# A routed two-layer transformer on one core: tokens sent to an expert list by scatter, results scattered in the loop, the second layer's norm by batches, its two attention halves overlapped

## The chip, the core and the metric

One NeuronCore of a Trainium2 chip: TensorE (PE, with its weight loads PEld), VectorE (DVE), ScalarE (ACT), GpSimd (POOL) and SyncE (SP), which run their own instruction streams and meet at semaphores. The metric is the device time of one execution in microseconds. Data is mostly float32.

## What is computed

Two layers on x of shape 4 x 512 x 128. Each has a modulated attention and a modulated expert block; this is the part around the change.

```python
x = x + ga * attn0(layernorm(x) * (1 + ca) + sa)
h = layernorm(x) * (1 + cb) + sb
# layer 0 experts: 14, top 1, hidden 256, gelu, weighted by the router's probability
x = x + gb * (sel * weights)
# layer 1: causal linear attention, 16 heads of 8
h = layernorm(x) * (1 + ca) + sa
q = (elu(q) + 1 + 1e-4) / sqrt(8);  k = elu(k) + 1 + 1e-4
out = num / den          # running sums of k v and of k along the sequence
x = x + ga * (layernorm(out @ Wout.T + bout) * gamma + beta)
# layer 1 experts: 8, top 1, hidden 512, gated by a sigmoid
```

## The kernel before

The 2048 tokens lie as 16 blocks of 128 rows, four blocks to a batch (`NT = 16`, `CT = 4`, `B = 4`). The first attention fills most of the time and runs on all engines in an order written out by hand. Its result is normed and modulated (`modulate`), and `router` gives each token an expert and a position `pos` in a list sorted by expert, padded so that a tile of 128 rows has one expert: at most `T0 = 29` tiles. TensorE inverts this map with one-hot matrices, which gives `tok_of`: the token of each list row.

First experts (`n = 0`). SyncE stores the modulated rows to `x_rows` in DRAM, then loads each tile's expert weights into a ring of ten slots (`load`); from the eleventh on a load waits for the result ten tiles back. GpSimd gathers the 29 tiles from `x_rows` by `tok_of` (L476, into the buffer that the trace calls `rel_v`), one indirect transfer each. `tile_products` on TensorE takes a tile through `turn` (transpose, L1402), `hidden` (L1414) and `result` (L1424). ScalarE applies gelu (L1114), VectorE copies the turned tile (`ready`, L887) and adds the second bias (`keep`, L903) into a ring of eight rows blocks `y_row`. ScalarE stores each to `y_list` in DRAM (L1125). When all are stored, GpSimd gathers 16 blocks from `y_list` by `pos` (L499), and `combine` weights and adds them (L870, L875) and takes statistics, batch by batch. The second experts (`n = 1`) work otherwise: GpSimd alternates a gather with a scatter of results by `tok_to` into `y_tok` (L485), and at the end SyncE loads `y_tok` in four pieces (L431).

Then `norm(2)` runs over all 16 blocks: aggregation (L546), standard deviation on ScalarE (L1020), normalisation (L554). TensorE transposes four batches (L1193), ScalarE scales them to `h_all` (L1029), TensorE makes the values (L1364), VectorE adds their bias into `v_one` (L931).

The linear attention is a hardware loop of two turns on each of four engines, each turn two batches, eight steps `s` (batch `u = s % 2`, block `c = s // 2`). A turn begins with four projections into four banks (L1489); VectorE takes the minimum of each with zero (L952), ScalarE the exponential (L1158), VectorE the maximum with the shifted projection and a constant (L955, L958, L960). TensorE transposes k (`turn0`, `turn1`), and in a step makes weights (L1483), output (L1504, L1513), the state product (L1519) and the output's transposes (`t{s}`, L1193); VectorE masks (L978) and normalises (`normalize`, L967 to L971). Each engine counts its steps on one semaphore; `nth` gives the count to wait for from the tables `PE1`, `DVE1`, `ACT1`, `POOL1`, and inside the loop it holds the loop register, so that a wait has a register instruction ahead of it. `v_cur` is a copy of the turn's values, since the loop reads them at fixed places.

Of the kernel before, what the change touches and what calls it, by code (L numbers as in the profile page):

```python
# [34 lines left out]
P = 128  # L35
# [21 lines left out]
XS = 8  # L57
YS = 8
# [29 lines left out]
def slot_of(g):  # L88
# [6 lines left out]
PE1 = (QK + ["turn0", "turn1", "a0"]  # L95
       + [e for s in STEPS for e in [f"out{s}"] + ([f"sum{s}"] if s // 2 < CT - 1 else []) + ([f"a{s + 1}"] if s + 1 in STEPS else []) + [f"t{s}"]])
AT_STEPS = [[f"den{s}", f"rden{s}", f"at{s}"] for s in STEPS]
DVE1 = (["v", "zero"] + [f"min{w}" for w in QK] + [f"{e}{w}" for w in QK for e in ("max", "fin")]
        + [e for s in STEPS for e in [f"m{n}_{s}" for n in range(3)] + (AT_STEPS[s - 1] if s else [])
           + ([f"state{s}"] if s // 2 < CT - 1 else [])] + AT_STEPS[-1])  # L100
ACT1 = [f"exp{w}" for w in QK] + ["ktok0", "ktok1"] + [e for s in STEPS for e in (f"raw{s}", f"out{s}")]
POOL1 = ["q0", "q1"] + [e for s in STEPS for e in [f"m{s}"] + ([f"q{s + 2}"] if s + 2 in STEPS else [])]
# [9 lines left out]
def nth(steps, name, turn=0):  # L112

    return turn * len(steps) + steps.index(name) + 1
# [7 lines left out]
def adaln_kernel(nc: bass.Bass, t: dict, out: bass.AP):  # L122
    with ExitStack() as ctx:
# [75 lines left out]
        pos = sb("pos", [P, NT], mybir.dt.uint32)  # L199
        tok_of = sb("tok_of", [P, TMAX], mybir.dt.uint32)  # L200
# [4 lines left out]
        bqk1 = sb("bqk1", [P, 2])  # L205
        den = sb("den", [P, 2, H])
# [44 lines left out]
        v_cur = later[:, n_one:n_one + 2 * CT * H * VW].rearrange("p (u c h f) -> p u c h f", u=2, c=CT, f=VW)  # L251

        state = later[:, n_one + 2 * CT * H * VW:n_one + 2 * CT * H * VW + 2 * H * 32].rearrange("p (u h f) -> p u h f", u=2, f=32)
# [23 lines left out]
        y_list = nc.dram_tensor("results_by_expert", [T0 * P, D], F32).ap()  # L277
# [11 lines left out]
        s_put, s_store = sem("tokens_stored"), sem("stored")  # L289
        s_got = [[sem(f"results{n}_{c}_loaded") for c in range(B)] for n in range(2)]  # L290
# [6 lines left out]
        ln_mv, ln_std, ln_norm, ln_turn, ln_h = sem("mean_var_ready"), sem("std_ready"), sem("norm_ready"), sem("norm_turned"), sem("h_ready")  # L297
        v_proj, v_done = sem("values_projected"), sem("values_ready")
# [41 lines left out]
        def lanes_of_prep(i):  # L340

            return 0 if i < HQ else 1 + (i - NPREP) // HQ

# [10 lines left out]
        def _(sp):  # L354
# [38 lines left out]
            spread_queries(0)  # L393
            for lb in range(1, NLB):
                spread_queries(lb)
                move_relative(lb - 1)
# [6 lines left out]
            for n, (E, F, T, before) in enumerate(MOE):  # L403
# [13 lines left out]
                for c in range(B):  # L417
# [9 lines left out]
                if n:  # L427
                    for u in range(YS):
                        sp.wait_ge(s_yrow[n][u], 16 * len(range(u, T, YS)))
                    for c in range(B):  # L430
                        sp.dma_start(x_norm[:, CT * c:CT * c + CT, :],  # L431
                                     y_tok[L * c:L * c + L, :].rearrange("(c p) d -> p c d", p=P)).then_inc(s_got[1][c], 16)
# [7 lines left out]
        def _(pool):  # L440
            x = B * HQ
            shape = [P, x, QG, H4]
            for k in range(NG):
# [24 lines left out]
            def exchange(n):  # L468
# [3 lines left out]
                def gather(j):  # L472

                    if j >= XS:
                        pool.wait_ge(s_xrow[j % XS], 16 * uses((XS, XS), n, j - XS))
                    pool.indirect_dma_start(out=x_row[n][:, j, :], out_offset=None, in_=x_rows,  # L476
# [1139 lines left out]
```

## Time and profile before

| | us |
|---|---|
| median of 3 runs (882.87 to 887.28) | 886.02 |
| the profiled execution's own time | 886.8 |
| its span, first to last instruction | 885.0 |
| PE busy (share of the span) | 714.8 (81%) |
| DVE busy | 543.1 (61%) |
| ACT busy | 401.2 (45%) |
| POOL busy | 281.2 (32%) |

The profile is of one execution, so sums are made against 886.8 and 885.0. Shares of busy time are means over stages with different limits: PE is near 100% through the first attention and stands still around the routers. In the page's forty slices the mean granted TensorE clock is 0.8 or more in the first 23 and between 0.5 and 1.0 in those behind. The part that the change touches lies between about 545 and 739 us.

### The profile page before, as it was taken

To read this page: it belongs to the slowest core of one execution; us is meant where nothing else is said; L and a number is where in the kernel's file an instruction comes from. 1 tells how busy PE (TensorE), PEld (TensorE's weight loads), DVE (VectorE), ACT (ScalarE), POOL (GpSimd) and SP (SyncE) were. 2 spreads that over 40 slices of the span, in tenths; PEclk is the share of its full clock that TensorE was granted. 3 is DMA by queue.
4 is the path that set the end of the run, shared out by engine and by line. 5 is a ranking of instruction groups with operands and counts; after the bars stand their busy time and mean duration, and the time that the engine had idled before them with its cause. 6 is when DMAs were issued, how large, how long until landed. Compare 5 with 4: busy or idle time off the path is not lost.

```text
span 885.0 us, 22213 instructions
## 1 busy us (share of the span) xinstructions
PE 714.8 (81%) x8869; PEld 508.1 (57%) x8869; DVE 543.1 (61%) x1273; ACT 401.2 (45%) x951; POOL 281.2 (32%) x260
## 2 busy tenths in 40 slices
PE   4789999999999999999999852781379696517992
PEld 2356666666666666666666641661246365517992
DVE  5646666657666676666766587233566666762554
ACT  3736666656656555666566321341222322203441
POOL 0033333333333333333332000745225251005741
PEclk9989999999999999999999975896589899657996
DMA  8300003000030100303000220781000003108753
GB/s 317 99 7 2 1 3 97 11 18 1 3 96 2 26 2 3 97 2 91 2 3 2 89 104 5 192 140 48 16 1 2 0 0 120 48 14 269 239 156 107
DMA packets 35582, 53.94 MB, mean 61 GB/s; under 512 B 8304, under 2 KB 26736, under 8 KB 35104
## 3 DMA queue, kind: packets, MB, share of 16 engines
q1 hardware_dynamic: 27824, 43.99, 16.5%
q0 software_dynamic: 2912, 5.97, 3.3%
q10 hardware_dynamic: 4752, 2.64, 1.0%
q8 instruction: 69, 1.13, 0.5%
q14 instruction: 25, 0.20, 0.1%
HBM read 36.60 MB, written 7.60 MB: 50 GB/s over the span
## 4 chain that ended last, share of the span: by engine, by line
PE 69%; DVE 14%; DMA 5%; POOL 5%; issue 4%; ACT 2%; SPq 1%; DVEq 0%; ACTq 0%; POOLq 0%
PE banks L1193 16%; PE banks L1252 13%; PE banks L1259 7%; PE banks L1307 6%; PE banks L1288 6%; POOL rel_v L476 3%; PE banks L1414 3%; PE banks L1411 2%; PE banks L1424 2%; PE banks L1483 2%; PE banks L1513 2%; PE banks L1504 2%; PE banks L1226 2%; DMA rel_v<-tokens,tok_of 2%; POOL x_norm L499 2%
## 5 line engine op out<-in xcount | busy, mean ns | idle before, releaser
L656 DVE TENSOR_REDUCE neg_max<-banks 128x1 f32<-128x512 f32 x256 | 175.5, 686 | 151.8 <-PE banks L1259 151.5
L1060 ACT ACTIVATE probs<-banks,neg_max 128x512 f32<-128x512 f32 x256 | 176.1, 688 | 168.8 <-DVE neg_max L656 168.8
L454 POOL TENSOR_TENSOR qst<-q,cst_h 128x512 f16<-128x512 f16 x64 | 66.5, 1039 | 284.1 <-PE banks L1259 279.7
L1193 PE MATMUL banks<-cst,probs 128*128 128x128 f32 x1024 | 137.4, 273 | 6.2 <-DVE ring L651 3.3
L1252 PE MATMUL banks<-rel_k,q2st 128*128 128x512 f16 x512 | 133.6, 384 | 8.4 <-POOL q2st L458 8.4
L1193 PEld LDWEIGHTS banks<-cst,probs 128*128 128x128 f32 x1024 | 119.3, 141 | 36.0 <-issue 9.6
L458 POOL TENSOR_TENSOR q2st<-q,cst_h 128x512 f16<-128x512 f16 x64 | 87.8, 1372 | 18.8 <-DMA q<-q 18.8
L476 POOL DMA_INDIRECT rel_v<-tokens,tok_of x52 | 49.7, 956 | 136.5 <-DVE tok_of L857 62.4
L651 DVE COPY ring<-banks 128x512 f32<-128x512 f32 x128 | 87.1, 681 | 1.9 <-PE banks L1193 1.8
L1067 ACT COPY ring<-banks 128x512 f32<-128x512 f32 x128 | 74.2, 580 | 12.4 <-PE banks L1193 12.4
L1259 PE MATMUL banks<-k,qst 128*32 128x512 f16 x1024 | 78.8, 385 | 0.0
L1288 PE MATMUL banks<-ring,rel_v 128*16 128x128 f32 x2048 | 78.1, 273 | 0.3 <-DVE ring L651 0.3
L1252 PEld LDWEIGHTS banks<-rel_k,q2st 128*128 128x128 f16 x512 | 39.7, 98 | 66.8 <-issue 36.0
L1193 PE MATMUL banks<-cst,x_norm 128*128 128x128 f32 x96 | 23.6, 407 | 62.3 <-DVE x_norm L554 38.5
L1288 PEld LDWEIGHTS banks<-ring,rel_v 128*16 128x16 f32 x2048 | 54.4, 97 | 28.7 <-issue 0.9
L1307 PE MATMUL banks<-ring,v_all 128*32 128x128 f32 x2048 | 67.0, 273 | 0.0
L1307 PEld LDWEIGHTS banks<-ring,v_all 128*32 128x32 f32 x2048 | 56.7, 110 | 0.5 <-issue 0.3
L1193 PEld LDWEIGHTS banks<-cst,x_norm 128*128 128x128 f32 x96 | 17.0, 214 | 67.2 <-DVE x_norm L554 40.7
L1060 ACT ACTIVATION_READ_ACCUMULATOR probs<-banks,neg_max 128x1 f32 x256 | 49.6, 194 | 0.0
L1414 PE MATMUL banks<-k,ring 128*128 128x128 f32 x300 | 45.0, 287 | 0.5 <-DVE k L887 0.3
L893 DVE SCALAR_TENSOR_TENSOR q<-banks,ring,q 128x128 f32<-128x128 f32 x92 | 25.9, 345 | 31.6 <-ACT q L1117 31.6
L1117 ACT ACTIVATE q<-banks,ring 128x128 f32<-128x128 f32 x92 | 26.3, 368 | 34.0 <-PE banks L1414 34.0
(200 smaller groups left out, 982.2 us busy)
## 6 DMA issues: line engine op xcount, KB each, us to landing
ring<-in_experts_dram SPq DMA_DIRECT2D x23, 516.0 KB
q<-q SPq DMA_DIRECT2D x32, 256.0 KB
ring<-in_experts_dram SPq DMA_DIRECT2D x29, 129.0 KB
rel_v<-in_rel_v_dram SPq DMA_DIRECT2D x1, 3584.0 KB, 16.1
tokens<-x_norm SPq DMA_DIRECT2D x8, 256.0 KB, 2.3
rel_v<-in_w_dram SPq DMA_DIRECT2D x1, 2048.0 KB, 7.6
results_by_expert<-k ACTq DMA_DIRECT2D x29, 64.0 KB, 4.2
ring<-in_w_dram SPq DMA_DIRECT2D x1, 1792.0 KB, 6.8
```

The source lines that it names most:

```text
L458: pool.tensor_tensor(q2st[:, u], q2[:, lb % 2, :, :, lanes].rearrange("p h x l -> p x l h"), bc(m_query.unsqueeze(1).unsqueeze(3), shape), ...
L476: pool.indirect_dma_start(out=x_row[n][:, j, :], out_offset=None, in_=x_rows, in_offset=bass.IndirectOffsetOnAxis(ap=tok_of[:, j:j + 1], a ...
L651: dve.tensor_copy(p_t[:, slot_of(group_at(s)), :, b, :], W[2 + k % 2].rearrange("p (c m) -> p c m", c=CT)).then_inc(kept_dve, 1)
L656: dve.tensor_reduce(neg_max[:, n % 4:n % 4 + 1], scores_bank(n), AX.X, ALU.max, negate=True).then_inc(max_ready, 1)
L1060: act.activation(probs[:, n % 4, :], scores_bank(n), ACT.Exp, bias=neg_max[:, n % 4:n % 4 + 1], accum_out=row_sum[:, b, g:g + 1]).then_inc ...
L1067: act.copy(p_t[:, slot_of(group_at(s)), :, b, :], W[2 + k % 2].rearrange("p (c m) -> p c m", c=CT)).then_inc(kept_act, 1)
L1193: ins = pe.transpose(dst[:, P * c:P * c + P], src(c), ident[:, :])
L1252: pe.matmul(scores_bank(n), q2st[:, u, HQ * b:HQ * b + HQ].rearrange("p q l h -> p (q l h)"), rel_k[:, half, XW - L - QG * g:XW - QG * g], ...
L1259: ins = pe.matmul(scores_bank(n)[32 * q:32 * q + 32, :], qst[:, s % 2, HQ * b + q].rearrange("p l h -> p (l h)"), k4[:, b, q, :], start=Fa ...
L1288: ins = pe.matmul(W[7][32 * pair:32 * pair + 2 * DK, P * (g % UG):P * (g % UG) + P], rel_v[:, y:y + 2, :].rearrange("p y d -> p (y d)"), c ...
L1307: ins = pe.matmul(W[4][32 * q:32 * q + 32, P * b:P * b + P], v_all[:, CT * b + c, 32 * q:32 * q + 32], p_t[:, lo:lo + UG, c, b, 32 * q:32 ...
L1414: ins = pe.matmul(W[2 * (j % 2)][:, P * f:P * f + P], w1[:, u, P * f:P * f + P], xT[:, j % 2, :], start=True, stop=True)
```

## The change

Six edits, all between the first router and the end of the linear attention.

1. The first experts' rows are no longer stored by token and gathered: once `pos` exists, GpSimd scatters the 16 blocks of `x_norm` to `x_list` in DRAM. SyncE cleared that list with zeros early in the first attention, and loads it back in four parts (tiles 0 to 1, 2 to 7, 8 to 15, 16 to 28) behind its first ten expert loads.
2. GpSimd scatters each tile's results by token inside the loop, as the second experts did; SyncE then loads them in four pieces. ScalarE's stores and the 16 gathers by `pos` go.
3. The norm behind the first experts goes batch by batch on VectorE, ScalarE and TensorE, with value products and their bias additions in between.
4. The two turns of the linear attention are written out instead of looped; the second turn's projections follow the first turn's last output, ahead of its last transposes.
5. The negative part of the features comes from ScalarE (relu of the negated projection), which then takes exp of its negation; VectorE's minima go.
6. `v_one` is read directly; the copy `v_cur` goes.

```diff
+PARTS = (0, 2, 8, 16, T0)
+for _k in HALVES:
+    PE1 += [(_k, e) for e in ("turn0", "turn1", "a0")]
...
+        PE1 += [(_k, f"a{_s + 1}")] if _s + 1 in STEPS else ahead(_k, QK)
+        PE1 += [(_k, f"t{_s}")]
...
+            sp.dma_start(x_list.rearrange("(j p) d -> p j d", p=P), bc(zeros[:, :].unsqueeze(1), [P, T0, D])).then_inc(s_empty, 16)
...
+                if n == 0:
+                    sp.wait_ge(s_sent, 16 * NT)
+                    for i, (lo, hi) in enumerate(zip(PARTS, PARTS[1:])):
+                        sp.dma_start(x_row[0][:, lo:hi, :], x_list[P * lo:P * hi, :].rearrange("(j p) d -> p j d", p=P)).then_inc(s_part[i], 16)
...
+                    for c in range(NT):
+                        pool.indirect_dma_start(out=x_list, out_offset=bass.IndirectOffsetOnAxis(ap=pos[:, c:c + 1], axis=0),
+                                                in_=x_norm[:, c, :], in_offset=None).then_inc(s_sent, 16)
+                    pool.wait_ge(r_tok, 1)
+                    for j in range(T):
+                        scatter(j)
-                for j in range(T):
-                    gather(j)
-                for u in range(YS):
-                    pool.wait_ge(s_yrow[n][u], 16 * len(range(u, T, YS)))
-                for c in range(NT):
-                    pool.indirect_dma_start(out=x_norm[:, c, :], out_offset=None, in_=y_list,
...
+            def batch_norm(c):
+                four = slice(CT * c, CT * c + CT)
+                stats_of(x_tok, c)
...
                     if n == 0:
                         dve.wait_ge(x_added, c + 1)
-                        stats_of(x_tok, c)
+                        batch_norm(c)
+                        if c:
+                            keep_values(c - 1)
...
-            norm(2, x_tok, True)
...
-                for i, w in enumerate(QK):
-                    pe(w)
-                    j = R_BQKV + i % 2
-                    done(dve.tensor_scalar(feat[:, i, :], W[i], vec[:, j:j + 1], 0.0, ALU.add, ALU.min))
...
-                    act.wait_ge(v1, nth(DVE1, f"min{w}", k))
-                    done(act.activation(feat[:, i, :], feat[:, i, :], ACT.Exp))
+                    act.wait_ge(p1, nth(PE1, w, k))
+                    done(act.activation(feat[:, i, :], W[i], ACT.Relu, scale=-1.0, bias=bqk_less[:, i % 2:i % 2 + 1]))
+                    act.wait_ge(a1, nth(ACT1, f"below{w}", k))
+                    done(act.activation(feat[:, i, :], feat[:, i, :], ACT.Exp, scale=-1.0))
```

GpSimd's own stream at the first experts, before and after. `rel_v` is the buffer of gathered tiles, `k` holds the result rows, L476 and L499 are gathers, L525 and L517 scatters.

```order
L466 MEMSET k 128x256
L476 DMA rel_v<-tokens,tok_of 128x128 x29
L499 DMA x_norm<-results_by_expert,pos 128x128 x16
L505 UNCONDITIONAL_BRANCH
L505 ISA
L512 TENSOR_TENSOR ring<-q,cst_h 128x512
```

```order
L501 MEMSET k 128x256
L525 DMA tokens_by_expert<-x_norm,pos 3712x128 x16
L517 DMA results_by_token<-k,tok_to 6144x128 x29
L549 TENSOR_TENSOR ring<-q,cst_h 128x512 x2
L556 TENSOR_TENSOR ring<-ring,cst 128x512
```

The 16 transfers stand ahead of the 29 now instead of behind them, and the loop's branch is gone.

ScalarE's stream from the first experts' last tile to the attention's features, before and after (L1020 and L1200 are the square roots, L1029 and L1202 the scaled copies to `h_all`).

```order
L1125 DMA results_by_expert<-k 128x128 x3
L1020 ACT_TABLE_LOAD
L1020 ACTIVATE std<-mean_var,cst 128x16
L1029 ACTIVATE h_all<-banks,modx 128x512 x4
L1152 UNCONDITIONAL_BRANCH
L1152 ISA
L1158 ACT_TABLE_LOAD
L1158 ACTIVATE q<-q 128x512
```

```order
L1200 ACTIVATE std<-mean_var,cst 128x4
L1202 ACTIVATE h_all<-banks,modx 128x512
L1209 ACTIVATE q<-banks,bqk_less 128x512
L1211 ACT_TABLE_LOAD
L1211 ACTIVATE q<-q 128x512
L1209 ACTIVATE q<-banks,bqk_less 128x512
L1211 ACTIVATE q<-q 128x512
```

The table load for exp stood ahead of all feature work; now it stands behind the first relu (L1209).

TensorE's stream around the seam of the two halves, before (the end of the turn, where the loop branches back to L1489) and after. L1513 and L1572 are output products, L1193 and L1246 transposes, L1489 and L1543 projections.

```order
L1513 MATMUL banks<-ring,rel_v 9x128 x4
L1472 REGISTER_ALU
L1193 MATMUL banks<-cst,q 128x128 x4
L1469 REGISTER_ALU
L1467 REGISTER_ALU
L1467 COMPARE_AND_BRANCH
```

```order
L1572 MATMUL banks<-ring,rel_v 9x128 x16
L1543 MATMUL banks<-h_all,wT 128x512 x4
L1246 MATMUL banks<-cst,q 128x128 x12
L1536 MATMUL banks<-ring,q 128x512 x4
```

The projections moved ahead of the last step's transposes, which now run together with the next turn's two sets for k (x12).

## Rows read from the trace of the kernel before

**Rows 1.** Chain of waits, 540 to 660 us: start us, length us, what

```profile
552.78 1.16 POOL rel_v L476
...
586.71 9.18 DMA rel_v<-tokens,tok_of
...
604.74 0.94 POOL x_norm L499
...
624.43 2.51 DMA x_norm<-results_by_expert,pos
...
637.90 5.08 PE banks L1364 x24
```

**Rows 2.** Stages: length; busy PE, PEld, DVE, ACT, POOL; granted clock; DMA share; GB/s

```profile
562.00:588.00 26.00, 24.40 (x177) 21.16 (x178) 9.61 (x40) 11.89 (x38) 19.60 (x22) 1.00 0.85 191
...
632.00:645.00 13.00, 10.15 (x48) 8.62 (x48) 7.67 (x33) 4.40 (x5) 0.00 (x0) 0.60 0.00 0
```

**Rows 3.** Timeline, end of the first router: start us, length us, engine, line, operation

```profile
544.69 0.17 DVE L838 CAST pos<-pos_f 128x16 uint32<-128x16 f32 x1
...
551.74 0.18 DVE L857 TENSOR_SCALAR tok_of<-banks 128x32 uint32<-128x32 f32 x1
```

**Rows 4.** Timeline, first expert loop: transposes of tiles 0, 23, 28, and first result

```profile
555.90 0.45 PE L1402 MATMUL banks<-cst,rel_v 128*128 128x128 f32 x1 [5.16 <-DMA rel_v<-tokens,tok_of]
...
561.62 0.29 DVE L903 TENSOR_TENSOR k<-banks,ring 128x128 f32<-128x128 f32 x1 [2.44 <-issue]
...
587.25 0.33 PE L1402 MATMUL banks<-cst,rel_v 128*128 128x128 f32 x1
...
597.11 0.32 PE L1402 MATMUL banks<-cst,rel_v 128*128 128x128 f32 x1
```

**Rows 5.** Timeline, end of the second expert loop: last scatter, loads, first use

```profile
870.91 0.97 POOL L485 DMA_INDIRECT results_by_token<-k,tok_to  x1 [0.57 <-DVE k L903]
...
873.29 2.03 SPq L431 DMA_DIRECT2D x_norm<-results_by_token  x4
...
876.13 0.90 DVE L872 TENSOR_TENSOR x_norm<-x_norm,ring 128x128 f32<-128x128 f32 x4 [5.50 <-DMA x_norm<-results_by_token]
```

**Rows 6.** Issues of the page: operation, count, median us from issue to landing

```profile
results_by_token<-k,tok_to POOLq DMA_INDIRECT x23, 4.0
```

**Rows 7.** Timeline, last batch weighted and summed, then the norm and the value additions

```profile
626.97 1.14 DVE L870 SCALAR_TENSOR_TENSOR x_norm<-x_norm,r_w,ring 128x128 f32<-128x128 f32 x4 [2.75 <-DMA x_norm<-results_by_expert,pos]
...
629.77 1.17 DVE L546 BATCH_NORM_AGGREGATE mean_var<-stats 128x2 f32<-128x6 f32 x16
...
631.68 4.19 DVE L554 TENSOR_SCALAR x_norm<-q,mean_var,rstd 128x128 f32<-128x128 f32 x16
...
640.01 0.89 DVE L931 TENSOR_TENSOR rel_v<-banks,brow 128x128 f32<-128x128 f32 x4 [3.69 <-PE banks L1364]
```

**Rows 8.** Timeline, projections and features of both attention halves

```profile
637.87 1.28 ACT L1158 ACT_TABLE_LOAD   x1
...
645.04 3.69 PE L1489 MATMUL banks<-h_all,wT 128*128 x8 [1.18 <-DVE rel_v L931]
...
649.56 0.63 ACT L1158 ACTIVATE q<-q 128x512 f32<-128x512 f32 x1 [0.17 <-DVE q L952]
...
654.35 1.11 PE L1193 MATMUL banks<-cst,q 128*128 128x128 f32 x4 [1.87 <-DVE q L960]
...
687.85 1.22 PE L1513 MATMUL banks<-ring,rel_v 128*9 128x128 f32 x32
...
689.78 0.66 PE L1193 MATMUL banks<-cst,q 128*128 128x128 f32 x4 [0.71 <-ACT q L1167]
...
691.09 0.29 DVE L971 TENSOR_TENSOR x_norm<-banks,rden 128x128 f32 x1 [0.15 <-DVE rden L969]
...
696.39 0.74 DVE L955 SCALAR_TENSOR_TENSOR q<-banks,bqk,q 128x512 f32<-128x512 f32 x1
```

**Rows 9.** Timeline, one attention step: weight load of the state product

```profile
668.71 0.30 PEld L1519 LDWEIGHTS banks<-rel_v,q 128*128 128x128 f32 x2 [0.22 <-issue]
```

More of the change, by code:

```diff
@@ L94, with in_turn, ahead @@
 STEPS = range(2 * CT)
[L95 to L102, printed above, removed]
+HALVES = range(B // 2)
+def in_turn(steps):
+    return [(k, e) for k in HALVES for e in steps(k)]
+def ahead(k, names):
+    return [(k + 1, e) for e in names] if k + 1 in HALVES else []
+PE1 = [(0, w) for w in QK]
+DVE1 = [(0, "zero")]
+for _k in HALVES:
+    PE1 += [(_k, e) for e in ("turn0", "turn1", "a0")]
+    DVE1 += [(_k, f"{e}{w}") for w in QK for e in ("max", "fin")]
+    for _s in STEPS:
+        PE1 += [(_k, f"out{_s}")] + ([(_k, f"sum{_s}")] if _s // 2 < CT - 1 else [])
+        PE1 += [(_k, f"a{_s + 1}")] if _s + 1 in STEPS else ahead(_k, QK)
+        PE1 += [(_k, f"t{_s}")]
+        DVE1 += [(_k, f"m{n}_{_s}") for n in range(3)] + ([(_k, f"{e}{_s - 1}") for e in ("den", "rden", "at")] if _s else [])
+        DVE1 += [(_k, f"state{_s}")] if _s // 2 < CT - 1 else []
+    DVE1 += ahead(_k, ["zero"]) + [(_k, f"{e}{STEPS[-1]}") for e in ("den", "rden", "at")]
+ACT1 = in_turn(lambda k: [f"{e}{w}" for w in QK for e in ("below", "exp")] + ["ktok0", "ktok1"] + [e for s in STEPS for e in (f"raw{s}", f"out{s}")])
+POOL1 = in_turn(lambda k: ["q0", "q1"] + [e for s in STEPS for e in [f"m{s}"] + ([f"q{s + 2}"] if s + 2 in STEPS else [])])
 CST = {}
@@ L112, in nth @@
 def nth(steps, name, turn=0):
[L114 removed]
+    return steps.index((turn, name)) + 1
 def cut(i, n=1):
@@ L494, in exchange, with scatter @@
[L494 to L500 removed]
+                def scatter(j):
+                    pool.wait_ge(y_ready, before + j + 1)
+                    pool.indirect_dma_start(out=y_tok, out_offset=bass.IndirectOffsetOnAxis(ap=tok_to[:, j:j + 1], axis=0),
+                                            in_=y_row[:, j % YS, :], in_offset=None).then_inc(s_yrow[n][j % YS], 16)
@@ L502, in _ @@
+                pool.wait_ge(s_put, 16 * B)
+                pool.wait_ge(r_tok, 2)
+                for j in range(T + XS):
+                    if j < T:
+                        gather(j)
+                    if j >= XS:
+                        scatter(j - XS)
             exchange(0)
-            with pool.Fori(0, B // 2) as k:
+            for k in HALVES:
                 def blocks(s):
@@ L1461, in _ @@
             tile_products(0)
-            turn_norm(2)
-            values_of(1)
-            pe.wait_ge(v_done, 1)
-            with pe.Fori(0, B // 2) as k:
+            for c in range(B):
+                pe.wait_ge(ln_norm, c + 1)
+                turn4(W[c], lambda i: x_norm[:, CT * c + i, :], ln_turn)
+                pe.wait_ge(ln_h, 2 * B + c + 1)
+                for i in range(CT):
+                    ins = pe.matmul(W[4 + c][:, P * i:P * i + P], h_all[:, c, P * i:P * i + P], wT[:, 6, :], start=True, stop=True)
+                ins.then_inc(v_proj, 1)
+            for k in HALVES:
                 def dv(name):
```

160 lines of the change are left out of this document (87 added, 73 removed).

## The prediction

> **What bounds the kernel now.** I read the chain of waits first. Through the first attention it is TensorE's work, which the change leaves alone but for a clearing transfer and two tiny instructions. From 552.8 to 627 us it is GpSimd and its queue [rows 1]: 29 gathers, the landing of the late ones (that of 586.71 is 9.18 us on the way), then 16 more gathers whose last lands at 626.94. Then come VectorE's norm, the transposes and value projections, and 16 linear-attention steps. The stage table shows what is short in each [rows 2]: in the tile loop the DMA engines are 85% busy beside a TensorE busy for 24.4 of 26 us, and from 632 to 645 us TensorE runs at a mean granted clock of 0.60, near the lower of its levels of 1.2 and 2.4 GHz. So I follow one path: the tile loop's entry, its pace, its exit, the norm, two halves of attention. Times below are in the profiled run (span 885.0 us, time 886.8).
>
> **Entry of the tile loop: later.** Before, the first gather starts 0.86 us after the list is written, at 552.78, and tile 0 is transposed at 555.90 [rows 1, 3, 4]. After, GpSimd scatters 16 blocks of x to their places, and may begin when the positions exist, at 544.86 [rows 3]; with the same 0.86 that is 545.7. The 16 gathers of the same size take (624.43 - 604.74) / 15 = 1.31 us each [rows 1], so the last scatter is issued at 545.7 + 15 x 1.31 = 565.4. A scatter lands 2.4 us after its issue on a quiet queue [rows 5] and 4.0 in the median beside weight loads [rows 6]; I take 2.9, between the two, since only SyncE's first ten expert loads run beside them: 568.3. SyncE stands in that wait with its remaining 19 expert loads behind it; ten tiles' weights are already there, so nobody misses them. Its first list part takes about 2.7 us, against 2.84 from issue to first use for a block twice as long [rows 5]: tile 0 is transposed at 571.0, **15.1 us later than before**.
>
> **The loop.** All tiles are then there within some microseconds, and no tile waits for its gather. In its place the 29 scatters of results run at GpSimd's 1.31 us. TensorE's own pace from tile 0 to tile 23 was (587.25 - 555.90) / 23 = 1.36 us, some waits for gathers included [rows 4]. I take 1.31. The first result came 6.0 us after the first transpose [rows 4]; the second tile need not wait for a gather now, so I take 5.3. The last scatter is issued at 571.0 + 5.3 + 0.3 + 28 x 1.31 = 613.3.
>
> **Exit.** Scatter issued to SyncE's four loads 2.4 us, to VectorE's first use 2.84 [rows 5]: results reach VectorE at **618.5**. Before, the four batches of gathers came in one after the other, the last at 626.97 [rows 7]. The loads wait for all eight ring places, so the four batches come together.
>
> **Norm by batches.** VectorE now does per batch: weighting, sum and statistics 2.8 us (626.97 to 629.77), aggregation about 0.35, the trip to ScalarE and reciprocal 0.74, and four normalisations 4.19 / 4 = 1.05 [rows 7]: 4.95. Two value additions of 0.92 [rows 7] stand ahead of the fourth norm. The chain is 4 x 4.95 + 2 x 0.92 = 21.6 us and, batches having arrived together, nearly all of it is on the path: 640.1. Then one batch's transposes, ScalarE's copy and the signals: before, from the last normalisation (631.68 + 4.19) to the value products (637.90) 2.03 [rows 1, 7]; then its value products, 5.08 / 3 = 1.7 [rows 1]. The q and k projections start at **643.9, before at 645.04 [rows 8]: -1.2**. So the parts almost cancel: the loop is entered 15.1 later, the results are complete 8.5 earlier than the last gather was, and the chain from there to the projections is 25.4 us instead of 18.1.
>
> **Features, first half.** Before, projection start to the second k transposition took 654.35 - 645.04 = 9.3 us [rows 8]. Now ScalarE does relu and exp for each of four: exp 0.63 from SBUF, relu between that and the 0.74 of VectorE's pass over the same PSUM bank [rows 8]; I take 0.7, and 0.13 for the two waits: 1.46. TensorE comes out of short bursts; between 632 and 645 us its mean granted clock was 0.60 [rows 2], and four transposes take 1.11 us out of such a stretch and 0.66 inside the loop [rows 8]. So I take the first projection at the 1.2 GHz level, twice 3.69 / 4 = 1.85. The function table's load (1.28 [rows 8]) ran in idle time before; the order now has it between the first relu and the first exp, on the path. Sum: 1.85 + 0.1 + 4 x 1.46 + 1.28 + VectorE's last two instructions, 0.74 and one about 0.45, 1.2 = 10.3: **+1.0**, if the projections were warm +0.1. On this price the Trainium skill, "ScalarE: Activation LUTs", section "Table sets: the hidden batching unit", says that cheap functions such as relu are in every set, so none is loaded for the relu, which the order confirms; it prices a switch at about 2.7 us, by which the sum would be 1.4 higher, but the trace's 1.28 decides.
>
> **Features, second half.** Projections now follow the eighth output step, at 687.85 + 1.22 = 689.07 [rows 8], and end 3.7 later, 692.8. Behind them stand the eighth step's transposes, and behind those VectorE's last normalisation, together 1.6 before (689.78 to 691.09 + 0.29) [rows 8]: with two signals VectorE starts the features at 694.5, not 696.39 [rows 8]: **-1.9**. ScalarE's exps are ahead of it by then (690.1 + 4 x 1.46 = 695.9). Removed with no effect: the copy of values, the minima on VectorE.
>
> **Loops written out.** TensorE's register step ahead of each wait goes. The trace shows 0.22 us of issue ahead of the state product in a step [rows 9]; whether the register step is in it no row tells. Per step 0 to 0.22, over 14 steps 0 to 3.1; most waits end on data, so I take 0.8: **-0.8**, and 0.2 at the loops' end.
>
> **Elsewhere, at nothing:** clearing the list (29 x 64 KB, behind the first query spreads on SyncE, where attention needs nothing from that queue for the next lanes; if it delayed them, the stationary operands would come late by the transfer's own length, once), one more VectorE instruction at the start, ScalarE's result stores (ScalarE waits for TensorE in each tile).
>
> **Sum:** -1.2 + 1.0 - 1.9 - 0.8 - 0.2 = -3.1: span 881.9, time 883.7 against the profiled run's 886.8. The median of the runs, 886.0, is 0.8 lower, so it goes to 882.9; I say **883**.
>
> **Rivals.**
> *Faster: the loop flows and the waits pay.* Pace (586.71 - 552.78) / 27 = 1.26, as the gathers had it [rows 1], landing at 2.4, the full 3.1 at the written-out waits: 882.9 - 1.4 - 0.5 - 2.3 = 878.7. For it: TensorE no longer waits for gathers; against: GpSimd's 1.31, and that most waits end on data.
> *Slower: the scatters' queue sets the pace.* It is the queue whose gather of 586.71 took 9.18 us [rows 1], and the last five tiles before came at (597.11 - 587.25) / 5 = 1.97 us [rows 4]. If scatters beside the 19 later expert loads go at 1.97, the ring of eight fills and each costs 0.66 more: 19 x 0.66 = +12.5, 895.4. It turns the result to slower from 1.58 us per scatter on (28 x 0.27 = 7.5, from 882.9 past 890.4). For it: DMA engines at 85% [rows 2]. Against: a tile moves 64 KB less (one transfer each way goes), and in the second expert stage the same scatters, each beside a gather and a larger weight load, landed in 4.0 us in the median [rows 6]. The Trainium skill, "DMA: Bandwidth & Descriptors", section "Rules for kernel authors", says that spreading transfers over issuing engines buys no bandwidth, as all share 16 engines; by it only the 64 KB less per tile would count, against this rival; no run here has shown it yet.
> *It does not do what it says:* the turns of the halves overlap, but the last normalisation still gates VectorE; the -1.9 goes too if VectorE's start is no earlier, and of the waits nothing is left: -1.2 + 1.0 - 0.2 = -0.4, 885.6.
>
> **How the numbers follow.** A run of this kernel tells about 0.5% (4.4 us) from no change, so "same" is 881.6 to 890.4. Forecast with its small neighbours, 0.36; it does not do what it says, 0.10; faster, 0.36, most of it just beyond the bound; slower by the queue, 0.18. So faster 0.36, same 0.46, slower 0.18. The bounds of entry (-1 to +1.5), loop pace (-1.7 to +1.7), features (-1 to +1) and waits (-2.3 to +0.8) give 877 to 888; one more microsecond for a mild lag of the queue: 877 to 889, with the heavy lag left out.
>
> **What would show it.** Tile 0 transposed near 571, last result scatter near 613, results at VectorE near 618.5, projections near 644, second features 694.5 minus what was won. Wrong entry: scatters landing after 570. Wrong loop: VectorE or TensorE waiting on results' ring places. Wrong features: a wait named ScalarE ahead of the second half's maxima.

## The result, and the profile after

The changed kernel takes 881.19 us in the median of 17 runs (878.21 to 883.64); the kernel before, run beside it on the same chip, 884.46 (882.17 to 888.66). The ratio is 0.9959 with an interval of 0.9945 to 0.9973: 0.41% or 3.6 us faster, inside the 0.5% that the prediction called "same". (As a time, 881.19 lies 0.4 us under the lower bound of 881.6, which was reckoned from a median of 886.0.) Its profiled execution took 879.93 us, its span is 878.1 us. The spans of the two profiled executions differ by 6.9 us (885.0 and 878.1), the medians by 3.3: steps summed over this pair overstate the change about twofold, and single terms of one microsecond rest on the rows, not on the totals.

The exchange first, from the timeline of the kernel after (start us, length us, engine, line, operation; in brackets the idle time before it and what ended it):

```profile
544.23 0.17 DVE L877 CAST pos<-pos_f 128x16 uint32<-128x16 f32 x1
...
545.28 1.15 POOL L525 DMA_INDIRECT tokens_by_expert<-x_norm,pos  x1 [55.55 <-DVE pos L877]
...
546.72 0.74 DVE L884 TENSOR_TENSOR q<-q,cst 128x512 f16<-128x512 f32 x1
...
546.74 0.96 POOL L525 DMA_INDIRECT tokens_by_expert<-x_norm,pos  x1 [0.30 <-issue]
...
547.39 2.28 DVE L885 TENSOR_TENSOR q<-lane,lane_row 128x2048 f16<-128x2048 f16 x1
...
548.01 2.50 POOL L525 DMA_INDIRECT tokens_by_expert<-x_norm,pos  x1 [0.30 <-issue]
...
566.07 0.97 POOL L525 DMA_INDIRECT tokens_by_expert<-x_norm,pos  x1 [0.30 <-issue]
...
570.57 0.45 PE L1451 MATMUL banks<-cst,rel_v 128*128 128x128 f32 x1 [20.23 <-DMA rel_v<-tokens_by_expert]
...
576.69 0.97 POOL L517 DMA_INDIRECT results_by_token<-k,tok_to  x1 [9.66 <-DVE k L966]
...
612.28 0.97 POOL L517 DMA_INDIRECT results_by_token<-k,tok_to  x1 [0.30 <-issue]
...
617.50 1.14 DVE L931 SCALAR_TENSOR_TENSOR x_norm<-x_norm,r_w,ring 128x128 f32<-128x128 f32 x4 [6.11 <-DMA x_norm<-results_by_token]
```

The 16 scatters into the list run from 545.28 to 566.07 and tile 0 is transposed at 570.57, against 555.90 before [rows 4]. The results' 29 scatters follow each other at (612.28 - 576.69) / 28 = 1.27 us. At 617.50 all four batches of results are there; before, the last came at 626.97 [rows 7]. The third scatter alone took 2.50 us, not 0.97; that comes back below. Then norm, projections, and the two halves of attention, from the same timeline:

```profile
637.21 1.11 DVE L911 TENSOR_SCALAR x_norm<-q,mean_var,rstd 128x128 f32<-128x128 f32 x4
...
642.23 5.42 PE L1543 MATMUL banks<-h_all,wT 128*128 128x512 f32 x8
...
644.18 0.69 ACT L1209 ACTIVATE q<-banks,bqk_less 128x512 f32<-128x512 f32 x1 [3.88 <-PE banks L1543]
...
644.89 1.28 ACT L1211 ACT_TABLE_LOAD   x1
...
646.18 0.63 ACT L1211 ACTIVATE q<-q 128x512 f32<-128x512 f32 x1
...
651.88 0.66 PE L1246 MATMUL banks<-cst,q 128*128 128x128 f32 x4 [1.87 <-DVE q L1013]
...
684.67 1.22 PE L1572 MATMUL banks<-ring,rel_v 128*9 128x128 f32 x32
...
685.82 3.70 PE L1543 MATMUL banks<-h_all,wT 128*128 128x512 f32 x8
...
695.60 1.12 PE L1246 MATMUL banks<-cst,q 128*128 128x128 f32 x4 [1.87 <-DVE q L1013]
...
732.51 1.97 PE L1246 MATMUL banks<-cst,x_norm 128*128 128x128 f32 x16 [0.88 <-DVE x_norm L1024]
```

The fourth norm ends at 638.32, the projections start at 642.23 (before 645.04 [rows 8]) and, for most of their time at the lower of TensorE's levels, take 5.42 us for what took 3.69. The table load stands between the first relu and the first exponential.

Of the kernel before, the second half's projections and its second k turn (the second transposition of k, `turn1`, behind which a half's steps begin):

```profile
691.98 3.70 PE L1489 MATMUL banks<-h_all,wT 128*128 x8 [1.55 <-DVE x_norm L971]
...
701.28 1.11 PE L1193 MATMUL banks<-cst,q 128*128 128x128 f32 x4 [1.86 <-DVE q L960]
```

Against the prediction, in the pair of profiles (the transposes at the end of attention stood at 738.98 before; the prediction's 0.8 for the loops is divided evenly over the halves, its 0.2 for their end is in the last row):

| stretch | before | after | difference | predicted |
|---|---|---|---|---|
| to the start of the projections | 645.04 | 642.23 | -2.8 | -1.2 |
| features, first half: start to second k turn | 9.31 | 9.65 | +0.3 | +1.0 |
| first half's steps, to the end of its eighth output | 34.72 | 34.01 | -0.7 | about -0.4 |
| eighth output to the second half's second k turn | 12.21 | 9.71 | -2.5 | -1.9 |
| second half's steps, to the transposes after attention | 37.70 | 36.91 | -0.8 | about -0.6 |
| sum | | | -6.5 | -3.1 |

### The profile page after: what moved, and what is told of

Same layout as the page of the kernel before. It is cut to its first block, busy times and chain, and to the rows that moved or that the text cites. A ratio compares the mean times of both kernels' runs of the same rounds, so it can differ in the third digit from the quotient of the medians.

```text
span 878.1 us, 21871 instructions
## 1 busy us (share of the span) xinstructions
PE 717.5 (82%) x8869; PEld 510.2 (58%) x8869; DVE 536.7 (61%) x1267; ACT 405.1 (46%) x961; POOL 282.9 (32%) x261
## 3 DMA queue, kind: packets, MB, share of 16 engines
q8 instruction: 72, 1.18, 0.6%
## 4 chain that ended last, share of the span: by engine, by line
PE 72%; DVE 14%; DMA 5%; issue 2%; POOL 2%; ACT 2%; SPq 1%; DVEq 0%; ACTq 0%; POOLq 0%
PE banks L1246 15%; PE banks L1305 13%; PE banks L1312 8%; PE banks L1360 6%; PE banks L1341 6%; PE banks L1463 4%; PE banks L1473 4%; PE banks L1460 2%; PE banks L1536 2%; PE banks L1572 2%; PE banks L1279 2%; PE banks L1561 2%; POOL tokens_by_expert L525 2%; DVE stats L575 1%; DMA q<-q 1%
## 5 line engine op out<-in xcount | busy, mean ns | idle before, releaser
L1246 PE MATMUL banks<-cst,probs 128*128 128x128 f32 x1024 | 137.1, 273 | 4.7 <-DVE ring L689 3.3
L1246 PEld LDWEIGHTS banks<-cst,probs 128*128 128x128 f32 x1024 | 119.3, 141 | 34.3 <-issue 7.9
L517 POOL DMA_INDIRECT results_by_token<-k,tok_to x52 | 50.6, 973 | 43.9 <-DVE k L966 35.3
L1246 PE MATMUL banks<-cst,x_norm 128*128 128x128 f32 x96 | 23.8, 405 | 46.2 <-DVE x_norm L811 17.6
L1246 PEld LDWEIGHTS banks<-cst,x_norm 128*128 128x128 f32 x96 | 16.8, 212 | 51.1 <-DVE x_norm L811 18.9
L511 POOL DMA_INDIRECT rel_v<-tokens,tok_of x23 | 22.1, 962 | 65.1 <-DVE tok_to L898 58.4
```

Of the source, the lines that this page charges most:

```text
L1246: ins = pe.transpose(dst[:, P * c:P * c + P], src(c), ident[:, :])
```

## Experiments

Each was timed against the kernel before on the same chip; ratios are to that kernel. The changed kernel stands at 0.9959.

### The expert stage taken back

```diff
-                    for c in range(NT):
-                        pool.indirect_dma_start(out=x_list, out_offset=bass.IndirectOffsetOnAxis(ap=pos[:, c:c + 1], axis=0),
-                                                in_=x_norm[:, c, :], in_offset=None).then_inc(s_sent, 16)
...
+                for j in range(T):
+                    gather(j)
+                for u in range(YS):
+                    pool.wait_ge(s_yrow[n][u], 16 * len(range(u, T, YS)))
+                for c in range(NT):
+                    pool.indirect_dma_start(out=x_norm[:, c, :], out_offset=None, in_=y_list,
+                                            in_offset=bass.IndirectOffsetOnAxis(ap=pos[:, c:c + 1], axis=0)).then_inc(s_got[0][c // CT], 16)
```

> Edit: the first expert stage as in the kernel before (tokens gathered by list, results stored by ScalarE and gathered in 16 blocks at the end), all else of the change kept: norm by batches, written-out loops, overlapped turns, relu on ScalarE. Theory (the scatter into the list gives up what the batches could have won): the four batches arrive about 5.3 us apart again, the last near 627, and VectorE's 5.0 us per batch (plus 0.9 of value additions) runs under the gathers of the next; the fourth norm ends near 633.2 instead of 638.3, the q and k projections start near 637.1 instead of 642.2, so 5 us under the changed kernel and 12 under the kernel before: about 872 us, ratio to before 0.987. Rival (the scatters are what gained): it loses the exchange's gain and stands at 884 or above, ratio 1.000. Second rival (GpSimd's gathers and VectorE's norm hold each other up, as the third scatter did that took 2.50 us beside a 2.28 us VectorE instruction): gathers of 1.31 us become up to 2.5, and the time is 880 to 884.

Measured: 875.77 us, ratio 0.9896 (0.9877 to 0.9916). The change's other parts with the old exchange are 0.6% faster than the whole change. Its timeline:

```profile
612.66 1.14 DVE L919 SCALAR_TENSOR_TENSOR x_norm<-x_norm,r_w,ring 128x128 f32<-128x128 f32 x4 [9.40 <-DMA x_norm<-results_by_expert,pos]
...
613.83 0.69 DVE L924 TENSOR_TENSOR q<-q,x_norm 128x512 f32<-128x512 f32 x1
...
613.90 1.44 POOL L523 DMA_INDIRECT x_norm<-results_by_expert,pos  x1 [0.30 <-issue]
...
626.09 0.94 POOL L523 DMA_INDIRECT x_norm<-results_by_expert,pos  x1 [0.30 <-issue]
...
629.42 1.13 DVE L919 SCALAR_TENSOR_TENSOR x_norm<-x_norm,r_w,ring 128x128 f32<-128x128 f32 x4
...
638.20 4.19 PE L1536 MATMUL banks<-h_all,wT 128*128 128x512 f32 x8
```

The first batch is weighted at 612.66, the fourth at 629.42; three batches' norms run under the gathers, and the projections start at 638.20, 4.0 us ahead of the changed kernel's. So the norm does hide where batches trickle in. It won less than expected, 0.9896 and not 0.987, and the interval leaves 0.987 out: the projections came 1.1 us later than the 637.1 expected, mostly because the fourth batch waited for VectorE and not for its gathers (below); the rest of the 3.8 us between 872 and the median has no row. With scatters nothing trickles in, because SyncE loads results only when all 29 scatters have landed; whether a batch could be loaded sooner was not tried.

### The exchange alone

```diff
+                if n == 0:
+                    sp.wait_ge(s_sent, 16 * NT)
+                    for i, (lo, hi) in enumerate(zip(PARTS, PARTS[1:])):
+                        sp.dma_start(x_row[0][:, lo:hi, :], x_list[P * lo:P * hi, :].rearrange("(j p) d -> p j d", p=P)).then_inc(s_part[i], 16)
```

> Edit: the kernel before with the first expert stage's exchange alone changed (tokens scattered to a cleared list, loaded in four parts, results scattered in the loop); norm over all 16 blocks, loops, minima and projections as before. Theory: tile 0 near 571, results at VectorE near 618 in all four batches at once; four weighted sums with statistics then take 4 x 2.8 = 11.2 us on the path that the gathers hid before, so the aggregation starts near 629.2, before at 629.77: -0.5, about 884 us, ratio 0.999. Rival (results complete 9 us earlier are worth 9 us): 876, ratio 0.990. Rival (entry 15 us later is not made up): 890 or more.

Measured: 884.3 us, ratio 1.0004 (0.9986 to 1.0022).

```profile
618.55 1.14 DVE L906 SCALAR_TENSOR_TENSOR x_norm<-x_norm,r_w,ring 128x128 f32<-128x128 f32 x4 [6.26 <-DMA x_norm<-results_by_token]
...
629.37 1.17 DVE L559 BATCH_NORM_AGGREGATE mean_var<-stats 128x2 f32<-128x6 f32 x16
```

Results stand at VectorE at 618.55, 8.4 us earlier than the last batch before, and the aggregation starts at 629.37 instead of 629.77 [rows 7]: the 10.8 us of weighted sums and statistics, which ran between the gathers' landings before, are now in one row. The exchange alone is worth nothing, to within 0.2%.

### The norm over all blocks at once

```diff
-                        batch_norm(c)
-                        if c:
-                            keep_values(c - 1)
+                        stats_of(x_tok, c)
...
-            keep_values(B - 1)
+            norm(2, x_tok, True)
+            for c in range(B):
+                keep_values(c)
```

> Edit: the changed kernel with the second norm over all 16 blocks at once again (statistics per batch, then one aggregation, one root, 16 normalisations, transposes of four batches, value products of four batches, value additions). Theory: results at VectorE near 617.5, four weighted sums with statistics 11.2 us, then the 15.3 us that lay between aggregation and projections before: projections near 644.0 instead of 642.2, +1.8, about 883, ratio 0.998. Rival (the batches hid the value products and additions whole, about 5 us): 886, ratio 1.002. Rival (batches are worth nothing when all results come together): 881.2, ratio 0.996.

Measured: 879.26 us, ratio 0.9953 (0.9935 to 0.9970). The third expectation: where all results come together, the batches are worth nothing.

```profile
617.91 1.14 DVE L931 SCALAR_TENSOR_TENSOR x_norm<-x_norm,r_w,ring 128x128 f32<-128x128 f32 x4 [6.16 <-DMA x_norm<-results_by_token]
...
636.85 5.41 PE L1515 MATMUL banks<-wT,h_all 128*128 128x128 f32 x32 [0.87 <-ACT h_all L1084]
...
642.10 3.60 PE L1540 MATMUL banks<-h_all,wT 128*128 128x512 f32 x8
```

From the first weighted sum to the projections it takes 24.2 us, with batches 24.7; expected was 1.8 more than with batches. That went between the value products and the projections: 645.04 - 637.90 = 7.14 us in the kernel before, 642.10 - 636.85 = 5.25 here. Before, TensorE waited ahead of the projections for VectorE's last value additions (1.18 us [rows 8]); in the changed kernel and in this one that wait stands ahead of the first output instead. It is a part of the change that neither the six edits nor the prediction name. A further 0.55 is the value products' own length, 5.96 us before for all four batches and 5.41 here.

From 632 to 645 us the two kernels differ in TensorE's clock (length, busy times with counts, granted clock, DMA share, GB/s; the norm at once, then the changed kernel):

```profile
632.00:645.00 13.00, 12.13 (x55) 9.23 (x55) 7.25 (x28) 4.93 (x6) 0.00 (x0) 0.69 0.00 0
```

```profile
632.00:645.00 13.00, 8.95 (x28) 6.30 (x29) 8.07 (x34) 2.65 (x5) 0.00 (x0) 0.50 0.00 0
```

With the norm at once TensorE has 12.13 us of work in these 13, after 16 transposes in a row, and its mean granted clock is 0.69; by batches it works in short pieces, 8.95 us, at 0.50, its lower level throughout. The batches hide three batches' transposes and value products, and pay with the projections, 5.42 us against 3.60. This holds over all the kernels here: 3.60 to 3.70 us in the four with the norm at once, 4.19 to 5.68 in the nine with batches. On the path it costs less: projections to second k turn 9.65 us by batches, 650.86 - 642.10 = 8.76 at once.

### Loops written out alone

```diff
-            with pe.Fori(0, B // 2) as k:
+            for k in range(B // 2):
```

(The same on VectorE, ScalarE and GpSimd; the waits take constants.)

> Edit: the kernel before, with the two rounds of linear attention written out on all four engines and constants in place of registers in each wait; nothing else. Theory (the register step costs nothing): the 0.22 us of issue ahead of the state product stays, a step keeps its 4.15 us, and only the loop's turn and end can give 0.2 to 0.5: about 884.2, ratio 0.9995. Rival (the prediction's term): 0.8 less in the steps and 0.2 at the end, 883.4; at its bound 3.1 less, 881.4, ratio 0.9965.

Measured: 884.28 us, ratio 1.0019 (0.9999 to 1.0040): no gain. The second step's output products in the kernel before, then lines of this run:

```profile
663.41 1.22 PE L1513 MATMUL banks<-ring,rel_v 128*9 128x128 f32 x32
```

```profile
640.55 3.70 PE L1489 MATMUL banks<-h_all,wT 128*128 128x512 f32 x8 [0.97 <-DVE rel_v L931]
...
659.00 1.22 PE L1513 MATMUL banks<-ring,rel_v 128*9 128x128 f32 x32
...
683.43 1.22 PE L1513 MATMUL banks<-ring,rel_v 128*9 128x128 f32 x32
...
685.36 0.66 PE L1193 MATMUL banks<-cst,q 128*128 128x128 f32 x4 [0.71 <-ACT q L1167]
...
686.90 3.70 PE L1489 MATMUL banks<-h_all,wT 128*128 128x512 f32 x8 [0.88 <-DVE x_norm L971]
```

The 0.22 us of issue ahead of the state product's weights is there with constants too, at 664.29 here and at 657.23 in the changed kernel, as before [rows 9]: it is no register step. The steps themselves do not shrink: from the second output to the eighth 683.43 - 659.00 = 24.43 us, before 687.85 - 663.41 = 24.44 [rows 8], in the changed kernel 24.44. Something shrinks only where the loop turned and ended: from the eighth transposes to the projections 1.54 us, before 691.98 - 689.78 = 2.20, and by 0.33 at the end of attention. The medians do not show this one microsecond. This run also shows how far a pair of profiles can be trusted: its code up to the projections is that of the kernel before, and they start at 640.55, 4.5 us earlier than there; 2.1 of that are the value products, 3.84 us here and 5.96 there, at another granted clock.

### Minima back on VectorE

```diff
-                    done(act.activation(feat[:, i, :], W[i], ACT.Relu, scale=-1.0, bias=bqk_less[:, i % 2:i % 2 + 1]))
+                        done(dve.tensor_scalar(feat[:, i, :], W[i], vec[:, j:j + 1], 0.0, ALU.add, ALU.min))
```

> Edit: the changed kernel with the features' negative part back on VectorE (four minima from the projections, ahead of the maxima), ScalarE does the exponentials alone; in the second half the minima stand ahead of the eighth normalisation. Theory (relu on ScalarE is about even: it takes 2.76 us of minima off VectorE and puts a 1.28 us table load on ScalarE's path): in the first half the last minimum ends 0.7 after the last projection, then four pairs of 1.19 us: second k turn about 53.2 - 42.2 = 11 us after the projections start if they are cold, 9.3 if warm, now 9.65; second half +0.2; together 0 to +1.5: 881 to 882.7, ratio to before 0.996 to 0.998. Rival (the relu frees VectorE of four minima on the path in both halves): +5.5, 886.7. Rival (the table load is the larger): -1.3, 879.9, ratio 0.9945.

Measured: 882.84 us, ratio 0.9981 (0.9963 to 1.0000), 0.2% above the changed kernel.

```profile
642.43 4.22 PE L1545 MATMUL banks<-h_all,wT 128*128 128x512 f32 x8
...
652.61 1.12 PE L1248 MATMUL banks<-cst,q 128*128 128x128 f32 x4 [1.76 <-DVE q L1017]
...
687.12 3.70 PE L1545 MATMUL banks<-h_all,wT 128*128 128x512 f32 x8
...
689.36 2.60 DVE L1006 TENSOR_SCALAR q<-banks,vec 128x512 f32<-128x512 f32 x4
...
697.47 1.11 PE L1248 MATMUL banks<-cst,q 128*128 128x128 f32 x4 [1.41 <-DVE q L1017]
```

Projections to second k turn 10.18 us in the first half (9.65 with relu), and in the second 697.47 - 687.12 = 10.35 (9.78 with relu): four minima of 0.65 each stand in VectorE's row ahead of the eighth normalisation and the maxima. The relu on ScalarE takes some 0.6 us off the second half, where the projections take 3.70 us in both kernels. In the first half it is 0.5, but there they took 4.22 us against 5.42, so this is no clean price.

### Table loaded ahead

```diff
+                if c == B - 1:
+                    act.activation(t_s[:, 0:1], std[:, 0:1], ACT.Exp, scale=-1.0)
                 act.wait_ge(ln_turn, 2 * B + c + 1)
```

> Edit: the changed kernel with one more ScalarE instruction, an exponential of one column, right behind the last batch's square root, so that the function table is loaded while TensorE transposes, not between the first relu and the first exponential. Theory: the 1.28 us of table load leave the path, the first exponential starts 0.7 after the first relu, and the last at most 1.28 earlier (it also waits for the fourth projection): -1.0 to -1.3, 880.0, ratio 0.9945; in the trace the second k turn stands 8.4 us after the projections' start, not 9.65. Rival (cold projections, 5.42 us for four, set the end): -0.3, 880.9.

Measured: 877.69 us, ratio 0.9919 (0.9890 to 0.9948).

```profile
635.11 1.28 ACT L1202 ACT_TABLE_LOAD   x1
...
640.37 5.37 PE L1545 MATMUL banks<-h_all,wT 128*128 128x512 f32 x8
...
644.02 0.69 ACT L1211 ACTIVATE q<-banks,bqk_less 128x512 f32<-128x512 f32 x1 [0.36 <-PE banks L1545]
...
649.20 0.66 PE L1248 MATMUL banks<-cst,q 128*128 128x128 f32 x4 [1.86 <-DVE q L1013]
```

The load sits in idle time, and the second k turn stands 8.83 us after the projections' start, not 9.65: 0.8 won. Of the rest of the 1.28, 0.36 is the second relu's new wait for its projection at the lower clock. The median moved by 0.4%, more than this; with an interval of 0.6% the part beyond 0.8 us is not explained by any row. The Trainium skill, "ScalarE: Activation LUTs", section "What ACT_TABLE_LOAD costs", gives a load as about 1.28 us and a switch with its drain as about 2.66; here the exponential starts 646.18 - 644.18 - 0.69 = 1.31 us after the relu's end, so the trace agrees with the load and shows no drain behind it.

### The halves' turn taken back

```diff
-                    elif k + 1 in HALVES:
-                        projections(k + 1)
                     ac(f"out{s}")
                     turn4(out_t, lambda n: out_sb[:, u, P * n:P * n + P], p1)
+                    if s + 1 not in STEPS and k + 1 in HALVES:
+                        projections(k + 1)
```

> Edit: the changed kernel with the second half's projections behind the transposes of the eighth output step again, and VectorE's clearing of the state behind the eighth normalisation; relu, exponentials and loops as changed. Theory (the overlap as ordered does not pay, because VectorE's maxima stand behind a normalisation that stands behind the transposes, which stand behind 3.7 us of projections): transposes 0.7 after the eighth output, projections 1.3 after it, first maximum 3.7 after it, not 4.8: second k turn 8.7 us after the eighth output, now 9.7 (12.2 in the kernel before): -1.0, 880.2, ratio 0.9948. Rival (the overlap is what took the seam from 12.2 to 9.7): +2.5, 883.7, ratio 0.9988.

Measured: 880.82 us, ratio 0.9955 (0.9933 to 0.9976): the same as the changed kernel.

```profile
684.71 1.22 PE L1573 MATMUL banks<-ring,rel_v 128*9 128x128 f32 x32
...
687.13 3.60 PE L1544 MATMUL banks<-h_all,wT 128*128 128x512 f32 x8
...
694.60 1.12 PE L1247 MATMUL banks<-cst,q 128*128 128x128 f32 x4 [1.86 <-DVE q L1014]
```

The eighth output ends at 684.71 + 1.22 = 685.93 here; the second k turn follows 8.67 us later, 9.71 in the changed kernel. With the relu on ScalarE, the order "projections first" thus loses a microsecond in the trace (the medians do not tell the two kernels apart): it puts the eighth transposes behind 3.7 us of projections, and VectorE's features wait for the normalisation behind those. So the overlap is not what took the turn from 12.21 to 9.71. Whether it pays with the minima on VectorE, which in the kernel with the minima back are done under the projections, was not run.

### One operand in PSUM beside the third scatter

```diff
+                    dve.tensor_scalar(W[5][:, P:2 * P], W[5][:, 0:P], float(P), None, ALU.subtract)
...
+                row = lane_row[:, :] if n else W[5][:, P:2 * P]
```

> Edit: the changed kernel with one operand of the 2.28 us VectorE comparison beside the third scatter (the row of lane numbers) kept in PSUM instead of SBUF for the first router; one small VectorE instruction more to put it there. Theory (a GpSimd DMA instruction that starts while VectorE runs an instruction with two SBUF operands waits for its end, as the third scatter did with 2.50 for 0.97 and the gathers of 1.42 beside a sum of two SBUF operands): the third scatter takes 0.97, the last one starts 1.5 earlier, tile 0 likewise, less 0.2 for the added instruction: -1.3, 879.9, ratio 0.9945. Rival (the length of the instruction or its 16-bit result is what holds GpSimd up): the third scatter still takes about 2.5, 881.3.

Measured: 879.89 us, ratio 0.9948 (0.9927 to 0.9968).

```profile
543.39 0.17 DVE L878 CAST pos<-pos_f 128x16 uint32<-128x16 f32 x1
...
546.54 2.27 DVE L887 TENSOR_TENSOR q<-lane,banks 128x2048 f16<-128x2048 f16 x1
...
547.17 0.97 POOL L525 DMA_INDIRECT tokens_by_expert<-x_norm,pos  x1 [0.30 <-issue]
...
568.22 0.44 PE L1453 MATMUL banks<-cst,rel_v 128*128 128x128 f32 x1 [18.73 <-DMA rel_v<-tokens_by_expert]
```

VectorE's comparison is as long as before (2.27 us), the third scatter beside it takes 0.97, and tile 0 is transposed 24.83 us after the positions, not 26.34. So the second SBUF operand held the scatter up, not the instruction's length or its 16-bit result. The median does not stand apart from the changed kernel's.

### What the pieces make together

```diff
+            for c in range(B):
+                keep_values(c)
             for k in HALVES:
```

This is the first of three: value additions behind the fourth norm, on top of the kernel with gathers and batches.

> Edit: the kernel with the first expert stage by gathers and the norm by batches (the first of these runs), with VectorE's value additions of all batches behind the fourth norm instead of one behind each. Theory (there VectorE's 5.6 us per batch, not the gathers' 5.3, set the end of the norm; without the 0.88 a batch takes 4.75 and waits for its gathers again): the fourth batch starts when its last gather lands, 2.5 after the issue of that gather, instead of 3.3 after it: -0.8, ratio to before 0.989. Rival (all three additions are on the path): -2.6, ratio 0.987. Rival (they are missed later, ahead of the features): 0 or slower, ratio 0.990 or more.

> Edit: the same kernel, with the exponential's table loaded behind the last square root and the second half's projections behind the eighth transposes as well. Theory: the gains found one by one add up: -0.8 - 1.3 - 1.0 against the run with gathers and batches alone (ratio 0.9896): ratio 0.986, about 872 us. Rival (they overlap, since cold projections end the first half's features in any case): ratio 0.988.

> Edit: the changed kernel (tokens and results by scatter) with all the small ones: lane numbers in PSUM, value additions behind the fourth norm, table loaded ahead, second half's projections behind the eighth transposes. Theory: -1.2, -1.8 (two additions ahead of the fourth norm), -1.0 and -1.0 against the changed kernel (ratio 0.996): ratio 0.990, about 876 us, and 4 us above the same kernel with gathers, since with scatters all four batches of the norm still lie behind the last result. Rival (with the small waits gone the scatter is as good as the gather): ratio 0.986.

Measured: 0.9870 (0.9836 to 0.9905), 0.9837 (0.9808 to 0.9867) and 0.9891 (0.9859 to 0.9924). The first is not clear of the 0.9896 without it, nor does it tell its expectation from its rivals; the trace does: in it the fourth batch starts 2.48 us after the issue of its last gather; with the additions between, it was 629.42 - 626.09 = 3.33:

```profile
627.37 0.94 POOL L523 DMA_INDIRECT x_norm<-results_by_expert,pos  x1 [0.30 <-issue]
...
629.85 1.14 DVE L919 SCALAR_TENSOR_TENSOR x_norm<-x_norm,r_w,ring 128x128 f32<-128x128 f32 x4
```

The second, 870.82 us, is the fastest of all, 1.6% or 14 us under the kernel before. The third, with scatters and every small repair, lies 0.5% above it, as expected; the two intervals just touch.

## Why the prediction came out as it did

- **The exchange: right, and shown.** The entry came at 570.57 (predicted 571.0), the last result's scatter at 612.28 (613.3), results at VectorE at 617.50 (618.5), and the text said that the parts almost cancel: alone, the exchange gives 1.0004. That the entry came out so close is partly luck, as errors inside cancelled: scatters go at 1.27 us, not 1.31 (0.6 less over 15), and tile 0 follows the last one's issue by 4.50 us, not 5.6; against that the third one lost 1.53 beside VectorE. The rival in which the scatters' queue goes at 1.97 did not occur. Of the faster rival the pace came (1.27 against 1.26), its 2.3 for the waits did not. The clearing shows no cost: the positions' last instruction starts at 544.23, before at 544.69 [rows 3].
- **Norm by batches: the sum near, its worth missed.** The chain took 20.8 us (predicted 21.6) and the projections started 1.7 us earlier than predicted. But the text saw that the batches come together and did not draw the consequence: that the norm by batches, which needs staggered batches, and the scatter, which removes the stagger, work against each other. Without the scatter the ratio is 0.9896, and with scatters the batches are worth nothing. The fourth combination, gathers with the norm at once and all else of the change, was not run; as the exchange alone gives 1.0004, an estimate for it is the 0.9953 of scatters with the norm at once. The text also passed over TensorE's wait for the value additions, which the change moved behind the projections (1.18 us before).
- **Features, first half: mis-sized.** Predicted +1.0, measured +0.34. The mechanism stands (table load 1.28 on the path, projections at the lower clock), but relu and exponential follow each other at 1.24 us with no gap, not 1.46: four times 0.22 less, and a quarter microsecond more at VectorE's end of the chain and in ScalarE's signals.
- **Features, second half: the size near, the cause wrong.** Of -1.9, measured -2.5, the step gave all to projections ahead of the eighth transposes, and said "Removed with no effect: the copy of values, the minima on VectorE". Taking the order back loses nothing, in the trace it gains 1.0 us. Of the 2.5, bringing the minima back costs 0.57, and 0.66 goes with the loop's turn, as the loops written out alone show. The other 1.3 us came while the copy (0.76 us in VectorE's row before) and the projections' wait for the eighth normalisation went and VectorE's clearing of the state moved ahead; how it divides between these was not tried apart.
- **Loops written out: wrong.** The step took 0.8 us for register steps ahead of the waits. From the second to the eighth output the steps take 24.4 us with registers and with constants, the 0.22 us stays, and the loops alone give 1.0019. What shrank in the trace is the loop's turn and end (0.66 and 0.33). What shortened the first half's steps by 0.7 in the pair of profiles is TensorE's clock after the features: the second k turn took 0.66 us there, 1.11 before, and over the 4.2 us from the first k turn the mean granted clock is 0.91, before 0.60. The second half's -0.8 is the end's 0.33 and its first two steps, 9.01 us against 9.46, before the same 24.4.
- **The total: right, in part by luck.** The medians moved by -3.3 us where -3.1 was forecast, but every stretch of the pair came out below its forecast, 3.4 us in all, and two steps had the wrong cause. That the medians differ by 3.3 us where the pair of profiles shows 6.9 is scatter between executions: two kernels with the same code up to the projections reached them 4.5 us apart. Of the 0.4%, the runs show that it is neither the exchange nor the batches; the trace shows a part for the minima, the parts of the copy and of the moved wait were not run apart.

## What to carry to other kernels

Finishing a transfer earlier gained nothing here, where its pieces had fed work on the way; before replacing a transfer in pieces by one that completes at once, count the work that ran under it. Two parts of one change can cancel each other, so run each with the other taken back: here the change is worth 0.4%, the change without its largest part, the exchange, 1.0%, and that with three small repairs 1.6%. A step listed as costing nothing deserves the question of which engine's row it stands in between two stages.

## What the runs showed of the hardware

- Some GpSimd DMAs with an index list that started while VectorE ran an instruction with two SBUF operands waited for its end: 2.50 us for 0.97 beside the comparison of 2.28 (547.39 + 2.28 + 0.84 = 550.51, the scatter's end), 1.44 for 0.94 beside a sum of 0.69 that began 0.07 earlier (613.83 and 613.90). With one operand in PSUM the wait is gone. Not all of them waited: the scatter of 546.74 began 0.02 us after such a VectorE instruction (546.72, 0.74 long) and took 0.96, and in the kernel before a gather that began 0.03 after one (617.69 and 617.72) took 0.94. The Trainium skill, "SBUF — State Buffer", section "Who interferes with whom", says that a VectorE instruction with two SBUF inputs contends with a GpSimd instruction that reads SBUF, and that the order of issue decides which one is blocked; the waits of 2.50 and 1.44 agree, the two starts within 0.03 us show no wait.
- Scatters by list are issued every 1.27 us and gathers every 1.25, 16 or 29 in a row, apart from that wait.
- The same four projections of the first half took 3.60 to 5.68 us in these kernels, with the granted clock with which TensorE came out of the value products: mean 0.69 over 632 to 645 us where they took 3.60, 0.50 where they took 5.42.
